# First attention of a two-layer gated block on one Trainium2 core: statistics and weight sums placed elsewhere in the threshold search, counts read one mark earlier, matmuls ahead of the first product

### Which function is being tuned?

```python
def _L0_xattn_ref(h, adj_raw, Wq, Wk, gamma_raw):   # h = ctx_512, adj_raw = layernorm(x)
    ...
    Q = (h @ Wq.T).reshape(b, n, H, d).transpose(0, 2, 1, 3)
    K = (h @ Wk.T).reshape(b, n, H, d).transpose(0, 2, 1, 3)
    sim = jnp.einsum('bhnd,bhmd->bnm', Q, K) / (jnp.sqrt(jnp.float32(d)) * H)
    k = max(1, int(n * TOP_K_RATIO))                 # 153 of 512
    topk_vals = jax.lax.top_k(sim, k)[0]
    threshold = topk_vals[:, :, -1:]
    sparse_mask = (sim >= threshold).astype(sim.dtype)
    A_learned = jax.nn.sigmoid(sim) * sparse_mask
    A_learned = (A_learned + jnp.swapaxes(A_learned, -1, -2)) * 0.5
    gamma = jax.nn.sigmoid(gamma_raw)
    return (1.0 - gamma) * adj_raw + gamma * A_learned
...
x = x + jnp.tanh(g_xattn[0]) * _L0_xattn_ref(ctx_512, _layernorm(x, axis=-1), ...)
x = x + jnp.tanh(g_ffn[0]) * _L0_ffn_ref(...)      # 8-bit activations, weights rounded to -1, 0, 1 by mean(abs(w))
x = x + jnp.tanh(g_xattn[1]) * _L1_xattn_ref(...)
x = x + jnp.tanh(g_ffn[1]) * _L1_ffn_ref(...)
```

### Which lines change?

- **Loads.** x's first quarter is issued ahead of the first weight piece; the order is x0, piece 0, x1, x2, piece 1, x3, piece 2.
- **TensorE** starts with 12 matmuls of ones by ones (128 x 128, fp32) into a bank not yet used.
- **Statistics of x** (`rows`): four tiles before the first `spread`, two more behind each of spreads 1, 3 and 5, and the last six tiles behind rounds 3, 4 and 5, two each. None is left at round 9.
- **Halved widths:** the 25 multiplications of `halves(g)` become one tensor_tensor of 128 x 25 x 8, by a table `pw` that GpSimd fills with 25 memsets at the start.
- **Counts:** in the alternating rounds, `cnt` of the round before is taken ahead of the round's last mark instead of behind it. `cb`, `lo` and `mid` stay behind the marks.
- **Marks:** VectorE has 6 of 8 tiles in two rounds of three (before: one of four) between rounds 3 and 45.
- **Weights:** one absolute sum a round in rounds 0 to 11; totals at rounds 12 to 14 (before 6 to 8); then four passes in five rounds, rounds 16 to 44.

```diff
 def on_vector(k):
-    return 6 if 2 < k < 46 and k % 4 == 0 else 5
+    return 6 if 2 < k < 46 and k % 3 else 5
 def weights_made(k):
-    return min(NW, 2 * k + 2) if k < 9 else min(3 * NW, NW + (2 * (k - 9) + 2) // 3)
+    return min(NW, k + 1) if k < 15 else min(3 * NW, NW + 4 * (k - 14) // 5)
 # front_sync
-        if b < 3:
-            ring(b)
         e.dma_start(K.X[:, 4 * b:4 * b + 4], xin[:, 4 * b:4 * b + 4]).then_inc(S_[f"d_x{b}"].sem, 16)
+        if b != 1:
+            ring(max(0, b - 1))
 # front_tensor
+    w.wait_ge(S_["const"], 1)
+    for _ in range(12):
+        e.matmul(PS[7][:, 0:128], K.onesf[:], K.onesf[:], start=True, stop=True)
     products(0)
...
-        if k == 7:
+        if k == 13:
 # front_vector, halves
-        for it in range(1, BISECT):
-            dc.inc(e.tensor_scalar(F.wi[:, it, c], F.sd[:, c], 1.105 * 0.5 ** it, None, ALU.mult))
+        shape = [128, BISECT - 1, 8]
+        w.wait_ge(S_["pw"], 1)
+        dc.inc(e.tensor_tensor(F.wi[:, 1:, c], F.sd[:, c].unsqueeze(1).broadcast_to(shape), F.pw[:, 1:].unsqueeze(2).broadcast_to(shape), ALU.mult))
-    def mark(k, g, it):
+    def mark(k, g, it, held):
         w.wait_ge(S_[f"mid{g}"], it + 1)
         for t in range(8 * g, 8 * g + on_vector(k)):
+            if held and t == 8 * g + on_vector(k) - 1:
+                count(*held)
             m = e.tensor_scalar(F.marks[:, t, :], F.sim[:, t, :], F.mid[:, t:t + 1], None, ALU.is_lt)
...
+    rows(range(0, 4))
     for t in range(8):
         spread(t)
+        if t in (1, 3, 5):
+            rows(range(t + 3, t + 5))
...
         elif k in (3, 4, 5):
-            rows(k - 3)
-        elif k == 9:
-            rows(3)
-        elif k == 6:
+            rows(range(2 * k + 4, 2 * k + 6))
+        elif k == 12:
...
-        elif k == 8:
+        elif k == 14:
```

More of the change, by code:

```diff
@@ L146 @@
 TAKEN["rms"] = ("nxf", 3)
+TAKEN["k1"] = ("pw", 1)
 TAKEN.update({"hk": ("qk", 8), "kh": ("qke", 8), "kl": ("sim", 16), "big": ("sime", 16), "rmul": ("md0", BISECT), "rope": ("md1", BISECT),
@@ L202, in __init__ @@
         self.wi = M.tile([128, BISECT, NT], F32, "wi")
+        self.pw = M.tile([128, BISECT], F32, "pw")
         self.mid = M.tile([128, NT], F32, "mid")
@@ L455, in halves, with count @@
         c = slice(8 * g, 8 * g + 8)
-        for it in range(1, BISECT):
-            dc.inc(e.tensor_scalar(F.wi[:, it, c], F.sd[:, c], 1.105 * 0.5 ** it, None, ALU.mult))
-    def mark(k, g, it):
+        shape = [128, BISECT - 1, 8]
+        w.wait_ge(S_["pw"], 1)
+        dc.inc(e.tensor_tensor(F.wi[:, 1:, c], F.sd[:, c].unsqueeze(1).broadcast_to(shape), F.pw[:, 1:].unsqueeze(2).broadcast_to(shape), ALU.mult))
+    def mark(k, g, it, held):
         w.wait_ge(S_[f"mid{g}"], it + 1)
         for t in range(8 * g, 8 * g + on_vector(k)):
+            if held and t == 8 * g + on_vector(k) - 1:
+                count(*held)
             m = e.tensor_scalar(F.marks[:, t, :], F.sim[:, t, :], F.mid[:, t:t + 1], None, ALU.is_lt)
         m.then_inc(S_[f"md{g}"].sem, 1)
-    def halve(g, it):
+    def count(g, it):
         c = slice(8 * g, 8 * g + 8)
@@ L468, in halve @@
         dc.inc(e.tensor_reduce(F.cnt[:, c], PS[7 - g][:, 0:128].rearrange("p (t c) -> p t c", t=8), AX, ALU.add))
+    def halve(g, it):
+        c = slice(8 * g, 8 * g + 8)
         w.wait_ge(dc.sem, dc.n)
@@ L489, in back, with rows @@
             e.scalar_tensor_tensor(K.X[:, t, :], PS[2 + t % 4][:], K.cc[:, 1:2], K.X[:, t, :], ALU.mult, ALU.add).then_inc(S_["x1"].sem, 1)
-    def rows(b):
-        w.wait_ge(S_[f"d_x{b}"], 16)
-        for t in range(4 * b, 4 * b + 4):
+    def rows(tiles):
+        for t in tiles:
+            w.wait_ge(S_[f"d_x{t // 4}"], 16)
             row_stats(e, w, dc, F.nm, K.X, t, S_["xs"])
+    rows(range(0, 4))
     for t in range(8):
         spread(t)
+        if t in (1, 3, 5):
+            rows(range(t + 3, t + 5))
     bounds(0)
@@ L500, in front_vector @@
     for k, (g, it) in enumerate(EVENTS):
-        mark(k, g, it)
-        if held and held[0] != g:
+        mark(k, g, it, held)
+        if held:
             halve(*held)
@@ L549, in front_vector @@
         if k + 1 == len(EVENTS) or EVENTS[k + 1][0] == g:
+            count(g, it)
             halve(g, it)
@@ L563, in front_gpsimd @@
     S_, F = K.S, K.F
+    for it in range(1, BISECT):
+        m = e.memset(F.pw[:, it:it + 1], 1.105 * 0.5 ** it)
+    m.then_inc(S_["pw"].sem, 1)
     w.wait_ge(S_["xs"], NT)
```

### Where does the old version spend its time?

How to read it: one execution, slowest core, us unless ns; L and a number is a source line. 1 busy time by engine, 2 the same in 40 slices (tenths; PEclk the granted TensorE clock), 3 DMA queues, 4 the chain that set the end, 5 groups by cost and what they waited for, 6 DMA issues and landing times.

```text
span 1888.8 us, 28736 instructions
## 1 busy us (share of the span) xinstructions
PE 1728.4 (92%) x10160; PEld 1205.3 (64%) x10216; DVE 1550.8 (82%) x2986; ACT 1090.7 (58%) x1893; POOL 816.1 (43%) x846
## 2 busy tenths in 40 slices
PE   6566779999997899999997899999999999979999
PEld 2566647666664666666664577777777777754554
DVE  4999878999999799989997777777777777758885
ACT  4799858868997122111112655556555655528886
POOL 0010013121220477776665756665666566752110
PEclk9799989999998999999999899999999999999999
DMA  5623024202342133432226222222213212130001
GB/s 200 261 90 113 1 89 135 90 1 68 111 144 95 51 96 85 133 91 66 73 59 191 78 65 59 62 58 59 74 46 79 55 45 68 34 134 6 24 23 40
DMA packets 73950, 153.59 MB, mean 81 GB/s; under 512 B 8272, under 2 KB 35152, under 8 KB 70608
## 3 DMA queue, kind: packets, MB, share of 16 engines
q1 hardware_dynamic: 71264, 147.75, 26.4%
q10 hardware_dynamic: 2544, 4.00, 0.6%
HBM read 104.53 MB, written 30.41 MB: 71 GB/s over the span
## 4 chain that ended last, share of the span: by engine, by line
PE 70%; DVE 15%; ACT 7%; POOL 3%; issue 3%; DMA 2%; SPq 1%; DVEq 0%; ACTq 0%; POOLq 0%
PE ps L1900 5%; PE ps L1944 5%; PE ps L1909 3%; PE ps L1525 3%; PE ps L1969 3%; PE ps L1970 3%; PE ps L1971 3%; PE ps L1085 3%; PE ps L1911 3%; DVE marks L462 3%; PE ps L1910 3%; PE ps L1114 3%; PE ps L1096 3%; PE ps L671 2%; PE ps L707 2%
## 5 line engine op out<-in xcount | busy, mean ns | idle before, releaser
L2129 POOL TENSOR_SCALAR E<-E,ri 128x512 f32<-128x512 f32 x256 | 396.1, 1565 | 230.3 <-DVE ri L2055 230.3
L1986 ACT ACTIVATE TH<-ps 128x512 fp32r<-128x512 f32 x256 | 140.1, 600 | 153.7 <-PE ps L1900 153.7
L1993 ACT ACTIVATE E<-ps,nm 128x512 f32<-128x512 f32 x256 | 175.0, 690 | 78.7 <-DVE nm L2049 78.7
L1734 POOL TENSOR_TENSOR R<-R,R 128x512 f32<-128x512 f32 x128 | 163.6, 1301 | 119.3 <-DVE R L1674 119.3
L2043 DVE TENSOR_TENSOR TL<-ps,TH 128x512 fp32r<-128x512 f32 x256 | 165.4, 685 | 33.6 <-ACT TH L1986 29.3
L1582 ACT ACTIVATE KH<-ps 128x512 fp32r<-128x512 f32 x64 | 38.3, 598 | 262.7 <-PE ps L1511 249.7
L2049 DVE TENSOR_REDUCE nm<-ps 128x1 f32<-128x512 f32 x256 | 162.8, 680 | 28.6 <-PE ps L1944 28.6
L1026 POOL TENSOR_SCALAR sc<-sc,gs 128x1 f32<-128x1 f32 x32 | 15.1, 471 | 367.8 <-DVE sc L911 204.3
L1900 PE MATMUL ps<-CST,E 128*128 128x128 f32 x1024 | 136.1, 275 | 10.0 <-POOL E L2129 7.5
L1900 PEld LDWEIGHTS ps<-CST,E 128*128 128x128 f32 x1024 | 120.0, 141 | 30.4 <-POOL E L2129 12.8
L902 DVE SCALAR_TENSOR_TENSOR U<-fTH,sc,ps 128x512 f32<-128x512 f32 x128 | 95.2, 744 | 50.5 <-PE ps L1096 30.1
(11 more groups left out here) (244 smaller groups left out, 4720.9 us busy)
## 6 DMA issues: line engine op xcount, KB each, us to landing
wr<-in_wff SPq DMA_DIRECT2D x24, 1024.0 KB, 5.2
aw<-in_wff SPq DMA_DIRECT2D x48, 512.0 KB, 4.3
scratch<-QS SPq DMA_DIRECT2D x128, 128.0 KB, 2.4
QR<-scratch SPq DMA_DIRECT2D x64, 256.0 KB, 3.8
KS<-KP SPq DMA_DIRECT2D x64, 256.0 KB, 3.9
wscr<-awb SPq DMA_DIRECT2D x24, 256.0 KB, 2.3
X<-in_x SPq DMA_DIRECT2D x4, 1024.0 KB, 14.0
WQ<-in_wqt SPq DMA_DIRECT2D x16, 256.0 KB, 3.0
```

Source lines behind the costliest of these rows:

```text
L1734: e.tensor_tensor(Q.r1[:, z, c, :], Q.r1[:, z, c, :], ask_r2(Q, n)[:, c, :], ALU.add).then_inc(S_["radd"].sem, 1)
L1993: e.activation(A.e[:, x % EB, :], PS[x % 4][:], ACT.Exp, bias=A.nm[:, c], accum_out=A.sm[:, c]).then_inc(S_["exp"].sem, 1)
L2129: e.tensor_scalar(A.e[:, z, :], A.e[:, z, :], A.ri[:, x % 8:x % 8 + 1], None, ALU.mult).then_inc(S_["pl"].sem, 1)
```

### How long did it take before?

| | us |
|---|---|
| three runs: median (lowest to highest) | 1885.95 (1883.01 to 1890.12) |
| the profiled execution, whole | 1890.6 |
| its span (first to last instruction) | 1888.8 |
| first mark of the search on VectorE | 29.68 |
| first round of the alternating part (round 6) | 78.97 |
| last round of it done, round 46 begins | 204.96 |
| first feed-forward matmuls of the steady part | about 266 |

### What did the forecast say?

The front was taken as bound by TensorE with ScalarE, then the chain of marks, counts and reduction, then VectorE from round 6. Terms summed to -8.2 on the median 1885.95, giving 1877.7 us, range 1872 to 1884.

### Faster or slower?

The kernel now needs 0.64% less time.

The changed kernel took 1878.09 us in the median of ten runs (1872.73 to 1884.29), the kernel before 1891.48 in ten runs on the same chip (1883.01 to 1895.5, the three known runs among them). The ratio is 0.9936 with a 95% interval of 0.9916 to 0.9956: 12.1 us, 0.44% to 0.84%, faster. Two later comparisons of the same two kernels gave 0.9932 [0.9911, 0.9953] and 0.9958 [0.9946, 0.9969]: 12.9 and 7.9 us. The mean of the three is 11.0 us; the forecast was 8.2.

What follows compares the result with a forecast made beforehand.

Steps and rivals of the forecast that it cites:

- rival (b): Rounds 6 to 8: counts soon at the high clock, little of the early reduction waits; -10.5 to -11.5, 1875; chance 0.27.
- start, up to round 1: First products and L300 run at the high clock behind the ones-matmuls: -3.0 us (0 to -3.5).
- round 1: With one weight piece instead of two ahead, ScalarE is free before the midpoint: -1.5 us (-1.3 to -1.5).
- round 2: Halved widths in one instruction, so the reduction waits only for TensorE: -0.8 us.
- rounds 3 to 5: Round 5 has less statistics but a sixth mark, 5.18 becoming 3.98: -1.2 us.
- rounds 6 to 15: Early reduction saves 0.12 a round, x's statistics leave round 9, some waits and cold counts: -2.1 us (-3.2 to -1).
- rounds 16 to 45: VectorE's extra marks cancel the early reduction's saving, 0.3 of waits: 0.0 us (-1 to +4).
- round 46 to the front's end: ScalarE 1.0 behind at round 45 instead of 0.60, sigmoids following on it: +0.4 us.
- Behind the front: Unedited code after about 266 us: everything moves as one, a microsecond saved in front is one of the whole.
- (a): Alternating rounds: the earlier reduction saves nothing, 40 rounds cost 0.12 more each; 1882.5; chance 0.13.
- (c): Alternating rounds: reduction waits for TensorE, which waits for ScalarE's marks; at 0.5 a round 1897.7; chance 0.06.
- (d): Start: the clock stays low, so the -3.0 shrinks to about -0.5; 1880.2; chance 0.12.

Runs made afterwards that it cites:

- the warm-up: The 12 ones-matmuls at TensorE's start: changed kernel without them 0.9955 of the kernel before; kernel before with only them added 0.9977.
- two weights a round: Changed kernel with the weights' absolute sums two a round in rounds 0 to 5 again; 0.9951 of the kernel before.
- the old marks: Changed kernel with VectorE's sixth mark in one round of four again, instead of two of three; 0.9963 of the kernel before.
- the late reduction: Changed kernel with the reduction of the counts behind the last mark again; 0.9959 of the kernel before.
- fillers: Changed kernel plus ones-matmuls in TensorE's pauses, 14 behind the third batch, 11 behind the counts of rounds 0 to 4; 0.9912 and 0.9916 of the kernel before.

### Why was the prediction right or wrong, by its own steps?

The time, 1878.09, stands 0.4 beside the forecast of 1877.7 and inside the range, but that closeness is partly chance: the gain was about 3 larger than summed, and the three known runs of before had a median 2.4 to 5.5 below that of the longer series (1885.95 against 1888.4 to 1891.5), which the forecast took as its base. On the gain, rival (b) came nearest. Term by term, with the first pair of traces, and the means of two traces before and three after:

| term | forecast | first pair | means |
|---|---|---|---|
| start, up to round 1 | -3.0 | -4.85 | -3.4 |
| round 1 | -1.5 | -1.51 | -1.4 |
| round 2 | -0.8 | -1.48 | -1.0 |
| rounds 3 to 5 | -1.2 | -0.43 | -1.0 |
| rounds 6 to 15 | -2.1 | -2.83 | -3.5 |
| rounds 16 to 45 | 0.0 | +0.10 | +0.1 |
| round 46 to the front's end | +0.4 | -0.22 | -0.3 |
| sum | -8.2 | -11.2 | -10.4 |

*Start.* The mechanism held: products and first batch at the high clock. The first pair's -4.85 lies beyond the stated 0 to -3.5: 3.67 of it are at ScalarE's first marks (29.11 against 32.78), the other 1.18 in the fourth batch (5.40 against 6.58). Three things were off. VectorE's margin of 1.1 was 0 in the first trace (midpoint 28.91 + 0.2 against ScalarE's 29.0) and 0.5 and 0.8 in the other two, which cost nothing as it happened. "The idle time ahead of the fourth batch and its 6.58 stay" was wrong as a constant: with the same pause it took 5.40, 3.70 and 5.18 in three traces of the changed kernel, 6.58 and 5.16 in two of before, so it is a matter of chance, worth up to 3 us in either kernel. And the price of the cold start was read from one execution; in the other the first batch was warm already. Timed, the warm-up is worth 4.4. The Trainium skill (TensorE: Matmul & The Clock Gate, Part 1) says that the moment of release changes from run to run; the traces of the kernel before agree: 3.69 and 1.98 for the same four instructions. With the warm-up, the first products took 1.96 to 2.33 in all eleven traces that have it, without it 3.49 to 3.75 in all three.

*Round 1.* Right in mechanism and size, and shown by the kernel with this edit alone taken out: its round 1 is 1.35 longer.

*Round 2.* Right where the counts are cold: the two other traces of the changed kernel have 6.74 and 6.70 for the round, 0.8 below 7.51. In the first its counts took 2.87 instead of 3.57, so the further 0.7 is the clock.

*Rounds 3 to 5.* Round 5 was forecast at 3.98 and was 4.00. That the first pair shows only -0.43 comes from rounds 3 and 4: their counts took 3.62 in the changed kernel and 3.24 and 3.25 in the first trace of before. Against the second trace of before, where they took 3.62 too, the term is 17.98 - 19.17 = -1.19, as forecast. The statistics of x that are left hide beside the counts, as said: in round 3 the reduction waits 2.18 for TensorE.

*Rounds 6 to 15.* The term that was mis-sized. Round 6's reduction waited 0.62 (forecast 0.45), the step was 0.20 to 0.21 (0.20), round 16 came 31.2, 31.1 and 31.0 behind round 6. The 0.7 of cold counts did not come: in the three traces of the changed kernel all counts of rounds 6 to 45 take 1.95, as rival (b) had it. Its reason, the early counts, is not shown: with two weights a round and with the old marks, both with early counts, round 6's counts still took 3.62, and with the late reduction they took 1.95. Whether the clock is up when round 6 begins differs from trace to trace. The other side of the term moved as well: before's 34.06 was 35.09 in its second trace, where round 6's counts took 3.60. Both hold some 0.7 of cold counts in round 11, behind the statistics of round 9, which the prediction did not name; as the new rounds were added up one by one and the old total was subtracted whole, the sum was right without it.

*Rounds 16 to 45.* Right: 2.80 and 3.18 a round, idle 0.3. The reserve was as thin as forecast, and what makes it enough is the division of the marks, as the run with the old one shows.

*End.* ScalarE began its marks of round 46 3.48 behind VectorE where it was 3.04, the 0.4 of the forecast. But it cost nothing: rounds 46 to 50 take 32.4 in all three traces of the changed kernel and 32.3 in both of before. The rest of the term is clock. The counts of rounds 46 and 51 are cold in all five traces; what differs is the work behind round 51. From 236 to 240 us the granted clock is 1.00 in the first trace of the changed kernel and 0.58 and 0.50 in the others, whose front ends 1.5 later behind round 46; from 248 to 252 us it is 1.00 in the first trace of before and 0.55 in the second, which needs 2.1 more.

*Behind the front.* The forecast that everything moves as one is not refuted but can't be seen: 4.3 us between the means of two and three traces, with single traces of one kernel 3.5 to 5.9 apart. Whether any of it is the edit's stays open.

*The rivals.* (a) falls by the late reduction's run. (c) exists, and opens with the old division of the marks. (d) did not occur in any trace. The chance of "within 0.5%" against "faster" was about even, and so was the outcome: two of three comparisons lie above the bound, one below.

### What carries over to other kernels?

Profile the kernel before more than once before a term is read from a cold stretch: the same instructions took 3.69 and 1.98 in two executions. Where the matrix engine alternates with a small vector step, try filling its pauses with throw-away matmuls that end before the next real one is due; here this was worth 3.8 and 7.9 us timed in two comparisons, and 5.6 in the trace by the start of round 46. Count side work on another engine at more than its own length if it leaves the matrix engine idle: four tiles' statistics cost 3.2 and some 0.7 to 1.0 of cold counts behind them. And when a reduction has a dependent step, put an independent instruction between them, but check that this does not open a wait elsewhere; here ScalarE's share of the marks had to shrink to keep it closed.

### What was not expected of the hardware?

- TensorE's clock had two values for identical work in identical places: the fourth batch took 3.70, 5.18, 5.40, 6.58 and 6.77 in traces with nearly the same pause (3.48 to 3.66) ahead of it. The first product behind the ones took 1.96 to 2.33.
- With fillers the counts of rounds 1 to 5 stayed at 1.95 behind pauses of 0.58 to 1.56, where they take 2.87 to 3.62 behind pauses of 3.09 to 3.50 in the changed kernel. TensorE did 2.67 of useless work in each pause, and rounds 3 and 4 became 1.6 shorter, rounds 1 and 2 0.6 to 0.8, round 5 not at all (against the changed kernel's second trace). The pause alone does not decide: round 46's counts come behind 2.37 in both kernels and are warm in one and cold in the other.
- A reduction of 128 x 128 sums from PSUM lets an independent mark behind it start 0.20 to 0.21 after it, and a dependent step 0.31 after it: 0.10 a round, 3.9 over 40 rounds.
- The unedited 1.62 ms behind the front varied by 11.6 between traces, as much as the whole change.
